# Expert outputs added by the scatter itself into one DRAM table, and the gated product kept in its PSUM bank

## The chip, the core and the metric

One core of a Trainium2 chip runs the kernel. Its engines are TensorE (PE, with PEld for its weight loads), VectorE (DVE), ScalarE (ACT), GpSimd (POOL) and SyncE (SP), each with its own instruction stream; they meet through semaphores. SP, ACT and POOL issue transfers, which 16 DMA engines carry out. The metric is the time of one execution on the device in microseconds (us), lower is better.

## The reference

A layer of a graph network for 6250 nodes of 256 values and 100000 edges, all in float32:

```
xn = layernorm(x)
x  = x + graph_attention(xn, edges) + linear_attention(xn) + bias
xn = layernorm(x)
gates, experts = top-2 of softmax(xn @ router)          # 8 experts, gates normalised
out = x + sum over the two experts e of gate_e * (silu(xn @ w1_e) * (xn @ w3_e)) @ w2_e
```

The hidden width of an expert is 682. Only the last three lines, and the x that they start from, matter to the change.

## The kernel before

The program is a row of stages with a barrier behind each: constants, projection, edges, combine, route, experts, finish. Each stage writes one instruction stream for each engine; waits on semaphores set the order, and every stream is in order.

**combine** (line 1167) runs over 50 tiles of 128 nodes, two tiles to a turn of its loop. SP loads x, the aggregated messages and the transposed nodes of a tile. POOL adds the bias to x (xb, line 1224). DVE divides the messages by their weight sums, adds xb to them (xa, line 1245), adds PE's product of the linear attention (x2, line 1259) and normalises x2 (bn_stats, bn_aggr, xn). In DVE's order the addition xa of the next tile stands ahead of xn of this one. x2 stays in SBUF for all 50 tiles (`x_after_mixing`). PE turns xn and multiplies it with the router.

**route** (1337) picks two experts for each node on DVE. POOL scatters each node's normalised row, with a tag of two words, twice into a DRAM table that is ordered by expert. The tag is 2 * node + k for the k-th choice, and the gate.

**experts** (1480) runs over blocks of 256 rows of one expert, 54 blocks with rows here, two to a turn. SP loads a block's rows and the expert's three weight matrices, ahead of their use. Each float32 operand is split in a high and a low part (ACT copies the high part, DVE or POOL subtracts it from the whole), and PE makes three products of the parts. The hidden width is worked in three groups g = 0, 1, 2, on two pairs of PSUM banks (ph1, ph3): PE makes both hidden products of a group, ACT takes SiLU of the first (s1, line 1755), DVE multiplies it with the second (h in SBUF, line 1671), ACT copies the high half of h (1758), DVE subtracts for the low half (1676), and PE multiplies both halves with w2. PE's order in a block is hidden(0), outputs(2) of the block before, hidden(1), outputs(0), the transposes of the next block, hidden(2), outputs(1); outputs(g) wait for the low half of group g. DVE scales the finished 256 rows with the gates (y, line 1655). POOL makes the low part of the next w2 (L1565), waits for y, and scatters the rows in two indirect DMAs of 128 rows of 1 KB each (line 1579) to row 2 * node + k of `expert_outputs`; filler rows carry an index out of bounds and are dropped. DVE copies a block's tags (L1648) once the scatters that last used their buffer have landed; the scaling of y waits for them too.

**finish** (1827) reads, in 13 steps of up to 512 nodes, both output rows of every node (SP), adds them and x2 (two additions on DVE), and stores the result (ACT).

## Time and profile before

| | us |
|---|---|
| median of three runs | 2482.5 |
| the three runs | 2479.5, 2482.5, 2483.99 |
| the profiled execution | 2480.17 |
| its span in the trace | 2478.3 |
| combine | 1342 to 1485 |
| experts | 1674 to 2405 |
| finish | 2420.3 to 2478.3 |

The span runs from the first to the last instruction of the profiled execution; its time of 2480.17 us is measured around it. Times in the views count from the span's start. A row of the view by windows gives the stretch, its length, then for PE, PEld, DVE, ACT and POOL the busy us (and instructions), then the clock granted to PE as a share of full speed, the mean busy share of the 16 DMA engines, and the GB/s that they moved. A row of a timeline gives start, length, engine, line, operation, output<-input, and in brackets how long the engine had been idle and for whom. The queue of an engine (POOLq, ACTq) shows its waits, drains and issues. "q10" and the like are DMA queues.

### The profile page before, as it was taken

The page shows a single profiled execution, that of the slowest core. Times are in us where ns is not written, and L with a number is a line of the kernel's source. Part 1 is how long each engine was busy: PE and PEld are TensorE (multiplying, and loading weights), DVE is VectorE, ACT ScalarE, POOL GpSimd, SP SyncE. Part 2 cuts the span into 40 slices and gives each one's busy share as a digit, 9 for nine tenths or more (in the row PEclk, how much of TensorE's full clock was granted, in tenths as well). Part 3 has the DMA queues.
Part 4 walks back from the last instruction along what each step waited for, and adds up shares of the span by engine and source line. Part 5 has one row for each costly group of instructions (what it writes and reads, how often), then busy time and mean ns, then how long its engine had stood idle before and what let it go on. Part 6 is the DMA issues. An engine that isn't in the chain of part 4 may idle for free. (4 is left out here: it accounts for less than half of the span.)

```text
span 2478.3 us, 47241 instructions
## 1 busy us (share of the span) xinstructions
PE 1988.9 (80%) x12040; PEld 1683.4 (68%) x12040; DVE 1714.0 (69%) x4490; ACT 1028.8 (42%) x2164; POOL 1290.0 (52%) x1267
## 2 busy tenths in 40 slices
PE   5999659889888888988897870008999999999970
PEld 4888546666666666666665660007999999999970
DVE  4887668877787778788776984115666676676654
ACT  3555223333333333333332441205666666666640
POOL 1333167777777777777772224732444444444440
PEclk9999868888888888888887775558999999999995
DMA  6222356666666666666673441227666566565548
GB/s 194 90 89 87 100 158 193 193 194 191 193 191 192 193 194 194 193 191 196 190 195 108 148 122 62 103 83 207 199 206 199 188 205 199 191 202 203 192 156 310
DMA packets 245483, 427.02 MB, mean 172 GB/s; under 512 B 47460, under 2 KB 157910, under 8 KB 245328
## 3 DMA queue, kind: packets, MB, share of 16 engines
q1 hardware_dynamic: 184996, 264.19, 33.4%
q0 software_dynamic: 54016, 156.13, 22.2%
q10 hardware_dynamic: 6444, 6.40, 0.7%
q8 instruction: 9, 0.15, 0.0%
q14 instruction: 18, 0.15, 0.0%
HBM read 355.23 MB, written 73.02 MB: 173 GB/s over the span
## 5 line engine op out<-in xcount | busy, mean ns | idle before, releaser
L609 POOL DMA_INDIRECT edge_G<-node_table,edge_idx x784 | 757.0, 966 | 278.7 <-issue 239.2
L873 PE MATMUL edge_O<-edge_G,edge_oh 128*128 128x264 f32 x1568 | 473.8, 465 | 0.0
L873 PEld LDWEIGHTS edge_O<-edge_G,edge_oh 128*128 128x128 f32 x1568 | 354.8, 233 | 75.4 <-issue 0.5
L1565 POOL TENSOR_TENSOR ffn_w_low<-ffn_w_whole,ffn_w_high 114x1536 fp32r<-114x1536 f32 x55 | 193.1, 3511 | 403.1 <-ACT ffn_w_high L1733 403.1
L837 PE MATMUL edge_R<-edge_erw,edge_oht 128*128 128x32 f32 x1582 | 219.9, 295 | 97.3 <-ACT edge_oht L772 97.0
L837 PEld LDWEIGHTS edge_R<-edge_erw,edge_oht 128*128 128x128 f32 x1582 | 211.7, 214 | 120.5 <-issue 75.9
L799 ACT ACTIVATE edge_weights<-edge_q 128x56 f32<-128x56 f32 x112 | 24.8, 221 | 630.0 <-DVE edge_q L702 624.4
L1733 ACT ACTIVATE ffn_w_high<-ffn_w_whole 128x1368 fp32r<-128x1368 f32 x165 | 227.8, 1380 | 7.3 <-DMA ffn_w_whole<-in_w2T 5.7
L717 DVE TENSOR_TENSOR edge_G<-edge_G,edge_weights 128x1792 f32<-128x1792 f32 x112 | 225.6, 2015 | 0.2 <-ACT edge_weights L799 0.2
L1635 DVE TENSOR_TENSOR ffn_w_low<-ffn_w_whole,ffn_w_high 128x1368 fp32r<-128x1368 f32 x110 | 174.3, 1584 | 27.7 <-ACT ffn_w_high L1733 25.5
L1676 DVE TENSOR_TENSOR ffn_h_low<-ffn_h,ffn_h_high 114x512 fp32r<-114x512 f32 x162 | 129.6, 800 | 76.1 <-ACT ffn_h_high L1758 76.1
L1771 PE MATMUL ffn_Ta<-ident,ffn_xr 128*128 128x128 f32 x112 | 17.4, 278 | 176.7 <-DMA ffn_xr<-rows_by_expert 176.7
L1758 ACT ACTIVATE ffn_h_high<-ffn_h 114x512 fp32r<-114x512 f32 x162 | 102.4, 632 | 125.6 <-DVE ffn_h L1671 125.6
L1579 POOL DMA_INDIRECT expert_outputs<-ffn_y,ffn_tags x108 | 120.7, 1118 | 41.9 <-issue 41.9
L1771 PEld LDWEIGHTS ffn_Ta<-ident,ffn_xr 128*128 128x128 f32 x112 | 13.2, 144 | 177.9 <-DMA ffn_xr<-rows_by_expert 177.9
L1387 POOL DMA_INDIRECT rows_by_expert<-route_rows,route_slot_now x100 | 98.5, 985 | 54.6 <-issue 29.9
L673 DVE TENSOR_TENSOR edge_z<-edge_G,edge_R 128x224 f32<-128x224 f32 x112 | 43.4, 387 | 117.6 <-DMA edge_G<-node_table,edge_idx 117.1
L740 DVE TENSOR_TENSOR edge_oh<-edge_iota,edge_rel 128x896 f32<-128x896 f32 x112 | 120.0, 1071 | 0.0
L772 ACT ACTIVATE edge_oht<-edge_gap,edge_one 112x896 f32<-112x896 f32 x113 | 117.7, 1042 | 3.7
L769 ACT ACTIVATE edge_gap<-edge_dstb,edge_wneg 112x896 f32<-112x896 int32 x113 | 115.9, 1026 | 0.0
L228 POOL DMA_DIRECT2D node_table<-proj_proj x50 | 27.0, 540 | 157.2 <-DVE proj_proj L279 156.9
L1224 POOL TENSOR_TENSOR comb_xb<-comb_x,comb_bias 128x256 f32<-128x256 f32 x50 | 36.4, 728 | 128.8 <-DMA comb_xT<-xn_transposed 98.2
(300 smaller groups left out, 5903.0 us busy)
## 6 DMA issues: line engine op xcount, KB each, us to landing
edge_dstb<-in_dst_cols SPq DMA_DIRECT2D x114, 448.0 KB
ffn_w_whole<-in_w1T SPq DMA_DIRECT2D x56, 684.0 KB, 6.3
ffn_w_whole<-in_w3T SPq DMA_DIRECT2D x56, 684.0 KB, 7.4
ffn_w_whole<-in_w2T SPq DMA_DIRECT2D x56, 684.0 KB
aggregate<-edge_osum SPq DMA_DIRECT2D x112, 132.0 KB
ffn_xr<-rows_by_expert SPq DMA_DIRECT2D x56, 258.0 KB, 2.7
edge_G<-node_table,edge_idx POOLq DMA_INDIRECT x784
fin_y<-expert_outputs SPq DMA_DIRECT2D x12, 1024.0 KB, 9.5
```

The source lines that it names most:

```text
L609: pool.indirect_dma_start(G[:, b, t, :], None, table, bass.IndirectOffsetOnAxis(idx[:, b, t:t + 1], 0)).then_inc(gathered[b], 16)
L717: dve.tensor_tensor(g4, g4, w_ps.rearrange("p (h t o) -> p t h o", h=H, o=1) .to_broadcast([P, ET, H, GDIM]), ALU.mult).then_inc(msg_ok[bp ...
L740: dve.tensor_tensor(oh[:, c, :, :], iota_ps.rearrange("p (o n) -> p o n", o=1).to_broadcast([P, ET, P]), rel[:, ds(g, 1), :].rearrange("p ...
L769: act.activation(gap[:, c, :], dstb[0:WINDOW, c, :], ACT.Abs, bias=wneg[0:WINDOW, ds(g, 1)]).then_inc(gap_ok[c], 1)
L772: act.activation(oht[0:WINDOW, c, :], gap[:, c, :], ACT.Relu, bias=one[0:WINDOW, 0:1], scale=-1.0).then_inc(oht_ok[c], 1)
L837: last = pe.matmul(pR[c][:, t * HT:(t + 1) * HT], oht[:, c, t * P:(t + 1) * P], erw[:, c, :], start=True, stop=True)
L873: pe.matmul(pO[c][:, 0:AGG], oh[:, c, t, :], G[:, b, t, 0:AGG], start=(t == 0), stop=False)
L1565: pool.tensor_tensor(w_low[2][:, b, :, :], w_whole[2][:, b, :, :], w_high[2][:, b, :, :].bitcast(F32), ALU.subtract).then_inc(w_low_ok[2], 1)
L1579: pool.indirect_dma_start(y_d, bass.IndirectOffsetOnAxis(tags[:, b, tt, 0:1].bitcast(I32), 0), y[:, b, tt, :], None, bounds_check=2 * NODE ...
L1635: dve.tensor_tensor(w_low[j][:, b, :, :], w_whole[j][:, b, :, :], w_high[j][:, b, :, :].bitcast(F32), ALU.subtract).then_inc(w_low_ok[j], 1)
L1676: dve.tensor_tensor(h_low[:, g, :, :], h[:, :, :], h_high[:, g, :, :].bitcast(F32), ALU.subtract).then_inc(h_low_ok[g], 1)
L1733: act.activation(w_high[j][:, b, :, :], w_whole[j][:, b, :, :], ACT.Copy).then_inc(w_high_ok[j], 1)
```

## The change

- combine stores each tile's x2 to a DRAM table `running_output` (POOL's DMA queue, 128 KB each) as soon as DVE has made it. x2 in SBUF is now a buffer of two tiles. 256 spare rows of the table are set to zero first.
- The tag of a routed row is the node's number for both choices; filler rows point at the spare rows, each at its own.
- The scatter of a block's outputs adds to the rows of `running_output` in DRAM instead of writing rows of its own. POOL issues it only after the scatters of the block before have landed. The check of bounds is gone.
- finish is one DRAM-to-DRAM transfer of the first 6250 rows to the output, issued by SP and seen as 128 pieces of 50000 bytes.
- In experts the product of SiLU and the second hidden product is written back to its PSUM bank (ph3) instead of to SBUF; ACT's copy and DVE's subtraction read it there. PE's waits before hidden() are for the low half instead of the product.

```diff
@@ -1151,20 +1151,19 @@
 def feed_forward(nc, x, xnT_d, agg_d, mix, b_out, router, w1T, w3T, w2T, ident, eps_col, zeros, out):
     E = EXPERTS
     sent_d = nc.dram_tensor("rows_by_expert", [E * CAP + BLK, SENT], F32).ap()
-    y_d = nc.dram_tensor("expert_outputs", [2 * NP, DIM], F32).ap()
+    total_d = nc.dram_tensor("running_output", [NP + BLK, DIM], F32).ap()
     with ExitStack() as outer:
         counts = outer.enter_context(nc.sbuf_tensor("counts", [P, E], F32))
-        x2 = outer.enter_context(nc.sbuf_tensor("x_after_mixing", [P, NT, DIM], F32))
         with ExitStack() as inner:
             xn = inner.enter_context(nc.sbuf_tensor("x_normalised", [P, NT, DIM], F32))
             logits = inner.enter_context(nc.sbuf_tensor("logits", [P, NT, E], F32))
-            combine(nc, x, xnT_d, agg_d, mix, b_out, router, ident, eps_col, x2, xn, logits)
+            combine(nc, x, xnT_d, agg_d, mix, b_out, router, ident, eps_col, zeros, total_d, xn, logits)
             route(nc, xn, logits, sent_d, counts)
-        experts(nc, sent_d, counts, w1T, w3T, w2T, ident, zeros, y_d)
-        finish(nc, x2, y_d, out)
-
-
-def combine(nc, x, xnT_d, agg_d, mix, b_out, router, ident, eps_col, x2, xn_kept, logits):
+        experts(nc, sent_d, counts, w1T, w3T, w2T, ident, zeros, total_d)
+        finish(nc, total_d, out)
+
+
+def combine(nc, x, xnT_d, agg_d, mix, b_out, router, ident, eps_col, zeros, total_d, xn_kept, logits):
 
 
 
@@ -1175,9 +1174,10 @@
         bias, rw, xb = sb("bias", [P, DIM]), sb("rw", [P, KC, E]), sb("xb", [P, 2, DIM])
         den, rden, gr, xa = sb("den", [P, 2, GHEADS]), sb("rden", [P, 2, GHEADS]), sb("gr", [P, 2, DIM]), sb("xa", [P, 2, DIM])
         stats, mv, sd, rs = sb("stats", [P, 2, 6]), sb("mv", [P, 2, 2]), sb("sd", [P, 2]), sb("rs", [P, 2])
-        xn, xT2 = sb("xn", [P, 2, DIM]), sb("xT2", [P, 2, KC * P])
+        xn, xT2, x2 = sb("xn", [P, 2, DIM]), sb("xT2", [P, 2, KC * P]), sb("x2", [P, 2, DIM])
         pm, pT, pl = [ps("m0"), ps("m1")], [ps("T0"), ps("T1")], [ps("l0"), ps("l1")]
-        const_in = sem("const_in")
+        const_in, spare_ok = sem("const_in"), sem("spare_ok")
+        x2_stored = sems("x2_stored")
         tile_in, biased, mixed, turned, xT2_ok, routed, lg_ok, kept = (
             sems(n) for n in ("tile_in", "biased", "mixed", "turned", "xT2", "routed", "lg", "kept"))
         den_ok, rden_ok, gr_ok, xa_ok, x2_ok, stats_ok, mv_ok, sd_ok, rs_ok, xn_ok = (
@@ -1215,6 +1215,7 @@
         @block.gpsimd
         def _(pool):
             pool.wait_ge(const_in, 32)
+            pool.dma_start(total_d[NP:NP + BLK, :].rearrange("(t p) n -> p t n", p=P), zeros[:, 0:2 * DIM].rearrange("p (t n) -> p t n", t=2)).then_inc(spare_ok, 16)
 
             @turns(pool, TURNS)
             def _(i):
@@ -1222,6 +1223,11 @@
                     pool.wait_ge(tile_in[b], 48 * i + 48)
                     pool.wait_ge(xa_ok[b], i)
                     pool.tensor_tensor(xb[:, b, :], xt[:, b, :], bias[:, :], ALU.add).then_inc(biased[b], 1)
+                    pool.wait_ge(x2_ok[b], i + 1)
+                    pool.dma_start(total_d[ds((2 * i + b) * P, P), :], x2[:, b, :]).then_inc(x2_stored[b], 16)
+            pool.wait_ge(spare_ok, 16)
+            for b in range(2):
+                pool.wait_ge(x2_stored[b], 16 * TURNS)
 
         @block.vector
         def _(dve):
@@ -1253,9 +1259,10 @@
             def _(i):
                 for b in range(2):
                     following, more = other(i, b, 1), exists(i, b, 1)
-                    x2_t = x2[:, ds(2 * i + b, 1), :].rearrange("p o n -> p (o n)")
+                    x2_t = x2[:, b, :]
                     dve.wait_ge(xa_ok[b], i + 1)
                     dve.wait_ge(mixed[b], i + 1)
+                    dve.wait_ge(x2_stored[b], 16 * i)
                     dve.tensor_tensor(x2_t, xa[:, b, :], pm[b][:, 0:DIM], ALU.add).then_inc(x2_ok[b], 1)
                     if more:
                         weight_sums(*following)
@@ -1369,7 +1376,7 @@
         def _(pool):
             pool.iota(iota_i[:, :], [[1, E]], base=0, channel_multiplier=0).then_inc(counted, 1)
             pool.iota(node_i[:, :], [[P, NT]], base=0, channel_multiplier=1).then_inc(counted, 1)
-            pool.iota(code[:, :, :], [[2 * P, NT], [1, 2]], base=0, channel_multiplier=2).then_inc(counted, 1)
+            pool.iota(code[:, :, :], [[P, NT], [0, 2]], base=0, channel_multiplier=1).then_inc(counted, 1)
             pool.memset(ones[:, :], 1.0).then_inc(counted, 1)
 
             pool.memset(upper[:, :], 1.0).then_inc(tri, 1)
@@ -1477,7 +1484,7 @@
             pe.matmul(p_rank[:, 0:NT * E], upper[:, :], every, start=True, stop=True).then_inc(ranked, 1)
 
 
-def experts(nc, sent_d, counts, w1T, w3T, w2T, ident, zeros, y_d):
+def experts(nc, sent_d, counts, w1T, w3T, w2T, ident, zeros, total_d):
 
 
 
@@ -1495,7 +1502,7 @@
         w_low = [sb(f"w_low{j}", [p, 2, n, m], F32R) for j, (p, n, m) in enumerate(shapes)]
         xr, tags, y = sb("xr", [P, 2, TB, SENT]), sb("tags", [P, 2, TB, 2]), sb("y", [P, 2, TB, DIM])
         x_high, x_low = sb("x_high", [P, 2, KC, BLK], F32R), sb("x_low", [P, 2, KC, BLK], F32R)
-        s1, h = sb("s1", [HW, 2, 2, BLK]), sb("h", [HW, 2, BLK])
+        s1 = sb("s1", [HW, 2, 2, BLK])
         h_high, h_low = sb("h_high", [HW, 3, 2, BLK], F32R), sb("h_low", [HW, 3, 2, BLK], F32R)
         J = NP // BLK
         ENTRIES = NBLK + 2
@@ -1557,7 +1564,7 @@
             pool.iota(cap_i[:, :], [[CAP, E]], base=0, channel_multiplier=0).then_inc(counted, 1)
             pool.iota(step_i[:, :], [[BLK, J]], base=0, channel_multiplier=0).then_inc(counted, 1)
             pool.iota(blk_i[:, :], [[1, ENTRIES]], base=0, channel_multiplier=0).then_inc(counted, 1)
-            pool.iota(filler[:, :, DIM:DIM + 1].bitcast(I32), [[0, TB], [0, 1]], base=2 * NP, channel_multiplier=0).then_inc(counted, 1)
+            pool.iota(filler[:, :, DIM:DIM + 1].bitcast(I32), [[P, TB], [0, 1]], base=NP, channel_multiplier=1).then_inc(counted, 1)
 
             def low_output_weights(i, b):
 
@@ -1574,10 +1581,12 @@
                     low_output_weights(*following(i, b))
                     pool.wait_ge(y_ok[b], TB * i + TB)
                     hold(pool)
+                    pool.wait_ge(stored[1 - b], 16 * TB * (i + b))
+                    hold(pool)
                     for tt in range(TB):
 
-                        pool.indirect_dma_start(y_d, bass.IndirectOffsetOnAxis(tags[:, b, tt, 0:1].bitcast(I32), 0),
-                                                y[:, b, tt, :], None, bounds_check=2 * NODES - 1, oob_is_err=False).then_inc(stored[b], 16)
+                        pool.indirect_dma_start(total_d, bass.IndirectOffsetOnAxis(tags[:, b, tt, 0:1].bitcast(I32), 0),
+                                                y[:, b, tt, :], None, compute_op=ALU.add).then_inc(stored[b], 16)
             for b in range(2):
                 pool.wait_ge(stored[b], filled * (16 * TB))
                 hold(pool)
@@ -1667,13 +1676,13 @@
                         q, nq = banks_of(i, b, g)
                         dve.wait_ge(s_ok[q], nq + 1)
 
-                        dve.wait_ge(h_low_ok[(g - 1) % 3], s + (g > 0))
-                        dve.tensor_tensor(h[:, :, :].rearrange("p c n -> p (c n)"), s1[:, q, :, :].rearrange("p c n -> p (c n)"),
+                        dve.tensor_tensor(ph3[q][0:HW, :], s1[:, q, :, :].rearrange("p c n -> p (c n)"),
                                           ph3[q][0:HW, :], ALU.mult).then_inc(h_ok[g], 1)
                         if g == 0 and exists(*before):
                             gated_rows(*before)
                         dve.wait_ge(h_high_ok[g], s + 1)
-                        dve.tensor_tensor(h_low[:, g, :, :], h[:, :, :], h_high[:, g, :, :].bitcast(F32), ALU.subtract).then_inc(h_low_ok[g], 1)
+                        dve.tensor_tensor(h_low[:, g, :, :].rearrange("p c n -> p (c n)"), ph3[q][0:HW, :],
+                                          h_high[:, g, :, :].rearrange("p c n -> p (c n)").bitcast(F32), ALU.subtract).then_inc(h_low_ok[g], 1)
 
                         if g == 1:
                             low_rows(*after)
@@ -1755,7 +1764,7 @@
                         act.activation(s1[:, q, :, :].rearrange("p c n -> p (c n)"), ph1[q][0:HW, :], ACT.Silu).then_inc(s_ok[q], 1)
                         act.wait_ge(h_ok[g], s + 1)
                         act.wait_ge(used[g], s)
-                        act.activation(h_high[:, g, :, :], h[:, :, :], ACT.Copy).then_inc(h_high_ok[g], 1)
+                        act.activation(h_high[:, g, :, :].rearrange("p c n -> p (c n)"), ph3[q][0:HW, :], ACT.Copy).then_inc(h_high_ok[g], 1)
                         if g == 1:
                             high_rows(*after)
                         high_weights(*after, g)
@@ -1809,60 +1818,32 @@
                     s = 2 * i + b
                     pe.wait_ge(x_low_ok[b], i + 1)
 
-                    pe.wait_ge(h_ok[1], s)
+                    pe.wait_ge(h_low_ok[1], s)
                     hidden(i, b, 0)
                     if exists(*preceding(i, b)):
                         outputs(*preceding(i, b), 2)
-                    pe.wait_ge(h_ok[2], s)
+                    pe.wait_ge(h_low_ok[2], s)
                     hidden(i, b, 1)
                     pe.wait_ge(y_ok[1 - b], TB * (i + b))
                     outputs(i, b, 0)
                     transposes(*following(i, b))
-                    pe.wait_ge(h_ok[0], s + 1)
+                    pe.wait_ge(h_low_ok[0], s + 1)
                     hidden(i, b, 2)
                     outputs(i, b, 1)
             outputs(last_turn, 1, 2)
 
 
-def finish(nc, x2, y_d, out):
-
-    W = 4
-    whole = NODES // (W * P)
-    steps = [(W * j, W, P) for j in range(whole)]
-    steps += [(r // P, 1, min(P, NODES - r)) for r in range(whole * W * P, NODES, P)]
+def finish(nc, total_d, out):
     with ExitStack() as ctx:
         sb, ps, sem, sems, hold = tools(nc, ctx, "fin")
-        B = 3
-        yt, ys = sb("y", [P, B, W, 2, DIM]), sb("ys", [P, B, W, DIM])
-        y_in, sum_ok, done, stored = (sems(n, B) for n in ("y_in", "sum", "done", "stored"))
+        copied = sem("copied")
         block = ctx.enter_context(nc.Block())
 
         @block.sync
         def _(sp):
-            for j, (t, w, n) in enumerate(steps):
-                b, u = j % B, j // B
-                sp.wait_ge(sum_ok[b], u)
-                sp.dma_start(yt[0:n, b, 0:w, :, :], y_d[2 * t * P:2 * (t * P + (w - 1) * P + n), :]
-                             .rearrange("(w p k) d -> p w k d", w=w, k=2)).then_inc(y_in[b], 16)
-
-        @block.vector
-        def _(dve):
-            for j, (t, w, n) in enumerate(steps):
-                b, u = j % B, j // B
-                dve.wait_ge(y_in[b], 16 * u + 16)
-                dve.wait_ge(stored[b], 16 * u)
-                dve.tensor_tensor(ys[0:n, b, 0:w, :], yt[0:n, b, 0:w, 0, :], yt[0:n, b, 0:w, 1, :], ALU.add).then_inc(sum_ok[b], 1)
-                dve.wait_ge(sum_ok[b], u + 1)
-                dve.tensor_tensor(ys[0:n, b, 0:w, :], ys[0:n, b, 0:w, :], x2[0:n, t:t + w, :], ALU.add).then_inc(done[b], 1)
-
-        @block.scalar
-        def _(act):
-            for j, (t, w, n) in enumerate(steps):
-                b, u = j % B, j // B
-                act.wait_ge(done[b], u + 1)
-                act.dma_start(out[t * P:t * P + (w - 1) * P + n, :].rearrange("(w p) d -> p w d", w=w), ys[0:n, b, 0:w, :]).then_inc(stored[b], 16)
-            for b in range(B):
-                act.wait_ge(stored[b], 16 * ((len(steps) + B - 1 - b) // B))
+            rows = [a.rearrange("n d -> (n d)").rearrange("(p m) -> p m", p=P) for a in (out, total_d[0:NODES, :])]
+            sp.dma_start(rows[0], rows[1]).then_inc(copied, 16)
+            sp.wait_ge(copied, 16)
 
 
 def kernel(**inputs):
```

## Rows read from the trace of the kernel before

**Rows 1.** View by windows: combine, experts, finish, and the finish's middle.

```profile
1342.00:1485.00 143.00, 117.82 (x500) 97.72 (x500) 121.63 (x447) 55.81 (x200) 36.41 (x50) 0.74 0.46 136
1674.00:2405.00 731.00, 718.16 (x6052) 717.20 (x6052) 493.63 (x652) 439.51 (x545) 310.02 (x161) 0.99 0.62 199
2420.30:2478.30 58.00, 0.00 (x0) 0.00 (x0) 30.25 (x26) 0.00 (x0) 0.00 (x0) 0.50 0.90 331
2426.00:2472.00 46.00, 0.00 (x0) 0.00 (x0) 29.31 (x24) 0.00 (x0) 0.00 (x0) 0.50 1.02 377
```

**Rows 2.** View of waits, 1780 to 2400 us: total us, times, longest.

```profile
POOL ffn_w_low L1565 <- ACT ffn_w_high L1733: 312.6, 47, 6.7
...
```

**Rows 3.** The chain that ended last: its first piece after issue.

```profile
2420.34 5.55 DMA fin_y<-expert_outputs
...
```

**Rows 4.** DMA view: queue of the stores, finish; loads of combine, us to landing.

```profile
q10 hardware_dynamic: 6444, 6.40, 26.8%
...
comb_x<-in_x SPq DMA_DIRECT2D x49, 128.0 KB, 2.0
```

**Rows 5.** One line's instructions (L1833, finish): ACT's queue leaves its last wait.

```profile
L1833 ACTq COMPARE_BRANCH  x1: 38/38/38, 2477.5 to 2477.5; - x1
```

**Rows 6.** Timeline of combine: the first bias addition, and one later tile.

```profile
1342.85 0.72 POOL L1224 TENSOR_TENSOR comb_xb<-comb_x,comb_bias 128x256 f32<-128x256 f32 x1 [30.60 <-DMA comb_rw<-in_router]
1343.68 0.42 DVE L1245 TENSOR_TENSOR comb_xa<-comb_gr,comb_xb 128x256 f32<-128x256 f32 x1 [1.79 <-POOL comb_xb L1224]
...
1403.87 0.73 POOL L1224 TENSOR_TENSOR comb_xb<-comb_x,comb_bias 128x256 f32<-128x256 f32 x1 [2.29 <-DMA comb_xT<-xn_transposed]
...
1405.15 0.42 DVE L1245 TENSOR_TENSOR comb_xa<-comb_gr,comb_xb 128x256 f32<-128x256 f32 x1
1405.86 0.42 DVE L1259 TENSOR_TENSOR x_after_mixing<-comb_xa,comb_m 128x256 f32 x1
```

**Rows 7.** Timeline of the projection stage: stores on POOL behind a DVE copy.

```profile
107.33 0.49 DVE L279 COPY proj_proj<-proj_P 128x320 f32<-128x320 f32 x1
...
108.48 0.54 POOL L228 DMA_DIRECT2D node_table<-proj_proj  x1 [2.85 <-DVE proj_proj L279]
109.08 0.54 POOL L229 DMA_DIRECT2D right_scores<-proj_proj  x1
...
114.63 0.54 POOL L225 DMA_DIRECT2D xn_transposed<-proj_xT  x1 [0.37 <-issue]
```

**Rows 8.** Tile view of x2: ns min/median/max, first and last start.

```profile
L1259 DVE TENSOR_TENSOR x_after_mixing<-comb_xa,comb_m x50: 408/420/423, 1345.0 to 1479.1; 128x256 f32 x46, 128x256 f32<-128x256 f32 x4
```

**Rows 9.** Line view: POOL's drain ending the projection, ACT's drain ending combine.

```profile
L154 POOLq DRAIN  x1: 3412/3412/3412, 278.0 to 278.0; - x1
...
L1172 ACTq DRAIN  x1: 208/208/208, 1484.0 to 1484.0; - x1
```

**Rows 10.** Groups by line and shape, 1780 to 2400 us: busy us, mean ns.

```profile
L1676 DVE TENSOR_TENSOR ffn_h_low<-ffn_h,ffn_h_high 114x512 fp32r<-114x512 f32 x141 | 113.0, 802 | 65.6 <-ACT ffn_h_high L1758 65.6
...
L1671 DVE TENSOR_TENSOR ffn_h<-ffn_s,ffn_h3a 114x512 f32<-114x512 f32 x71 | 48.8, 688 | 51.2 <-ACT ffn_s L1755 50.0
```

**Rows 11.** Timelines of POOL, DVE and PE around one block of experts.

```profile
2179.15 3.51 POOL L1565 TENSOR_TENSOR ffn_w_low<-ffn_w_whole,ffn_w_high 114x1536 fp32r<-114x1536 f32 x1 [6.60 <-ACT ffn_w_high L1733]
...
2184.47 1.18 POOL L1579 DMA_INDIRECT expert_outputs<-ffn_y,ffn_tags  x1 [0.30 <-issue]
2192.36 3.51 POOL L1565 TENSOR_TENSOR ffn_w_low<-ffn_w_whole,ffn_w_high 114x1536 fp32r<-114x1536 f32 x1 [6.71 <-ACT ffn_w_high L1733]
...
2182.23 0.98 DVE L1676 TENSOR_TENSOR ffn_h_low<-ffn_h,ffn_h_high 114x512 fp32r<-114x512 f32 x1
...
2193.88 0.69 DVE L1671 TENSOR_TENSOR ffn_h<-ffn_s,ffn_h3a 114x512 f32<-114x512 f32 x1 [2.17 <-ACT ffn_s L1755]
...
2184.02 0.28 PE L1776 MATMUL ffn_ya<-ffn_w_high,ffn_h_high 114*128 114x256 f32 x1
```

**Rows 12.** Tile view of the tags: landing of the 108 scatters.

```profile
DMA to landing us min/median/max: 2.1/5.2/7.1
```

## What the change will do to the time

> **What bounds the kernel now.** I read the busy time by stretch first, because the mean shares of a program with six stages say little. Three stretches matter here [rows 1]. In the expert stage (1674 to 2405 us) TensorE is busy 718 of 731 us at clock 0.99. The view of waits for 1780 to 2400 us has nine rows and none belongs to PE (the first is POOL's [rows 2]): POOL, ACT and DVE wait for someone there, PE for nobody, so TensorE's own work sets that stage. In the combining stage (1342 to 1485 us) DVE has most of the work, 121.6 of 143 us. In the finish (2420.3 to 2478.3 us) the DMA engines are busy for 0.90 of the stretch and 1.02 in its middle, at 377 GB/s; the chain that ended last begins there and never leaves it [rows 3]. The finish is a pure transfer stage of 58.0 us: 6.4 MB are written [rows 4] and, two rows for each node, twice that read. The reader should see that an edit inside the expert stage is free as long as PE stays fed, that DVE's order in the combining stage has no reserve, and that the finish is worth 58 us in all.
>
> **The finish.** It loses 13 loads, 26 DVE additions and 13 stores and gets one DRAM-to-DRAM transfer of 6.4 MB. Of the 58.0 us nothing is kept but the ends: 2.0 us from the issue of a small transfer to its landing [rows 4], and 0.8 us from the last landing (ACT leaves its wait at 2477.5) to the end of the span [rows 5]. Between them stands the volume. No transfer of the trace has DRAM at both ends, so I bound it. Low: the engines pass 6.4 MB once at the 377 GB/s of the finish's middle [rows 1], 17.0 us. High: each byte crosses DRAM twice, once read and once written, and the 377 GB/s is what all crossings share: 12.8 MB, 34.0 us. I take the high end, since every transfer behind the 377 GB/s crosses DRAM exactly once. New finish: 2.0 + 34.0 + 0.8 = 36.8 us, so **-21.2 us** (at the low end -38.2).
>
> A page gives a price for this copy. The Trainium skill (DMA: Bandwidth & Descriptors, section "Latency and other measured facts") calls 207 to 214 GB/s per direction the full rate of copies between HBM tensors; as an estimate from that page, 6.4 MB would take 30 us and the whole sum would fall by 4 us. No run so far shows such a copy.
>
> **The combining stage.** Each of its 50 tiles now ends with a store of 128 KB on POOL's queue, and POOL holds it with a wait for DVE's x2. Behind that waiting instruction on POOL stands the bias addition of the next tile (L1224), and DVE needs that before its own addition xa (L1245), after which come xn and the next x2 in DVE's order. Before, POOL adds the bias as soon as the tile's loads land, 1403.87 us in the tile shown, and its result lies ready when DVE comes to it at 1405.15 [rows 6]. Now a ring closes: x2, store, bias, xa, x2.
>
> Its length from rows. From DVE's end to POOL's store: in the first stage POOL issues stores of the same form (a DRAM address made from the loop register, held by a DVE result); DVE ends at 107.33 + 0.49 = 107.82 and POOL's store begins at 108.48 [rows 7], 0.66 us. The store holds POOL for 0.54 us, and the next instruction follows 0.06 us later within a turn and 0.37 us later across the loop's end [rows 7]. The bias addition takes 0.73 us [rows 6], the hand-over to DVE 0.11 us (the stage's first addition: POOL ends at 1343.57, DVE starts at 1343.68 [rows 6]). From the start of xa to the end of the next x2 it is 1405.86 + 0.42 - 1405.15 = 1.13 us [rows 6], rounded to 1.1. Sum: 0.66 + 0.54 + 0.06 + 0.73 + 0.11 + 1.1 = 3.20 us for the first tile of a turn and 3.51 across the loop's end, mean 3.35. Today x2 starts 50 times between 1345.0 and 1479.1 us [rows 8], 2.74 us a tile. 49 x (3.35 - 2.74) = **+29.9 us**. DVE's other work between x2 and xa is at most 2.74 - 1.1 = 1.6 us today and fits in the 2.1 us that POOL needs there, so it adds nothing.
>
> Smaller terms. The store of zeros into the spare rows stands ahead of the first bias addition: 0.54 + 0.06 = **+0.6 us**. DVE's new wait for the store of two tiles ago costs nothing: it lands 2.0 us after its issue [rows 4], and two tiles are over 6 us. The loads on SP wait for xa and the product of PE, two tiles ahead, and get more time than before. At the stage's end POOL now drains after DMAs of its own. That took 3.4 us after the first stage's stores [rows 9]. From the last x2's end at 1479.5 the stage now ends with ACT's drain at 1484.2, 4.7 us later [rows 9]; POOL's way is 0.66 + 2.0 + 3.4 = 6.1 us: **+1.4 us**. The changed pattern of the iota in routing costs nothing (same shape).
>
> **The product in PSUM.** Per block it changes three DVE products, three DVE subtractions and three ACT copies, 162 of each in all. The subtraction goes from two SBUF operands (802 ns) to one in PSUM (the product itself, 688 ns, is the nearest row) [rows 10]; ACT's copy reads PSUM, as its SiLU does already. The product now writes PSUM, which no DVE row shows; below it costs its 688 ns, and above I bound it by what the chain has to spare, 0.81 us in the tightest group: the low half of group 0 ends at 2183.21 and PE starts on it at 2184.02 [rows 11]. All of it hides behind PE: **0**. Were PE to wait, each 0.1 us lost on group 0 would cost 54 x 0.1 = 5 us. The wait taken from DVE was for DVE's own earlier subtraction. PE's waits for the low half in place of the product are met already: the output products ahead of them in PE's order waited for the same semaphores.
>
> **The accumulating scatter.** 108 scatters of 128 rows now add in DRAM, and POOL waits for the block before. Behind that wait stand the two scatters and the low half of the next output weights (L1565), for which PE would wait. The block before was issued 13.2 us earlier (2179.15 to 2192.36 is one block) and lands after 5.2 us in the median, 7.1 at most [rows 11, 12]; before L1565 POOL idles 6.7 us. What an accumulating write costs no row shows. Below: as a plain one, 0. Above: DVE's tag copy for the next block (L1648) needs the landing too, DVE's next step behind it starts at 2193.88, 9.4 us after the second scatter's issue at 2184.47, and its chain has 0.81 us to spare: a landing up to 10.2 us is free [rows 11], twice today's median, and each us beyond it costs 54 us. The DMA engines have room for a second pass over 12.7 MB: their share is 0.62 [rows 1]. I take **0** in the loop, and **+1.0 us** once for the last scatter's later landing, half the 2.1 us that a scatter without traffic needs [rows 12]. POOL's drain behind it stays.
>
> **The sum.** -21.2 + 29.9 + 0.6 + 1.4 + 1.0 = +11.7 us on the profiled execution's 2480.17 us: 2491.9 us. That execution lies 2.3 us under the median of the runs shown (2482.5), so I forecast **2494.2 us**, 0.5% slower. 0.2% (5 us) is about what a measurement here can tell from no change.
>
> **The rivals.**
> *The copy counts its bytes once.* The volume then takes 17.0 us: 2494.2 - 17.0 = 2477.2 us, 0.2% below the median. For it: the engines, at 1.02 busy, not DRAM, may be what holds the finish at 377 GB/s. Against it: nothing in the trace has moved DRAM to DRAM. Chance 0.2.
> *POOL's store fits.* This one ends faster. If POOL makes the store's address ahead of the wait, the 0.66 us can shrink to a bare hand-over, 0.11 us [rows 6]. With no price for the loop's end the ring is then 2.65 us, shorter than today's 2.74 us a tile; the 29.9 us fall away and the kernel takes 2464 us. It decides at a ring of 3.11 us: there the stage adds 49 x 0.37 = 18.2 us, just what the other terms give back. Against it: the store of the first stage, the same form in the same kind of loop, begins 0.66 us late. Chance 0.1.
> *The scatter stalls the blocks.* If an accumulating scatter lands after 11.2 us instead of 5.2, the tags come 1 us late in each of 54 blocks: 2494.2 + 54 = 2548 us. For it: every row is read as well as written; against: room of a factor of two. Chance 0.17.
> *The forecast*, 0.53; its own range 2487 to 2502 (the ring 0.1 us either way, the copy 30 to 36 us).
>
> **Numbers.** Faster by over 0.2%: the second rival and a third of the first, 0.17. Within 0.2%: the rest of the first and the forecast's lowest end, 0.18. Slower: 0.65. The range runs from 2474 us (below the first rival) to 2516 us (a scatter 0.4 us too late); left out are most of the second rival and of the third, 0.2.
>
> **What would show it.** Right: x2 starts 3.3 us apart, DVE waits before xa for POOL's bias addition about 50 times, and POOL's store begins 0.6 to 0.7 us after x2; PE still waits for nobody in the expert stage; the copy takes 30 to 36 us. Wrong: xa without a wait; a copy under 25 us; waits of PE on low halves or low weights, or of DVE before L1648's successors, with scatters landing after 10 us.

## The result and the profile after

The changed kernel takes 2504.8 us in the median (four runs, 2501.9 to 2506.7), before 2482.3 us: the ratio is 1.0088, 95% interval 1.0074 to 1.0102. The profiled execution took 2506.7 us, its span is 2505.1 us, 26.8 us more than before. I cut both spans at SP's first load of a stage (in the finish its first transfer); route begins at its first work and so takes in the set-up of the expert stage:

| us | before | after | difference | forecast |
|---|---|---|---|---|
| up to combine | 1337.6 | 1336.4 | -1.3 | 0 |
| combine | 147.5 | 173.1 | +25.7 | +31.9 |
| route | 189.2 | 189.4 | +0.1 | 0 |
| experts | 746.1 | 783.1 | +37.0 | +1.0 |
| finish | 58.0 | 23.2 | -34.8 | -21.2 |

The view by windows for the same three stretches (combine, experts, finish), which answers to [rows 1]:

```profile
1336.36:1509.47 173.11, 143.74 (x500) 116.95 (x500) 122.14 (x450) 55.22 (x202) 65.58 (x101) 0.59 0.51 155
1698.83:2481.93 783.10, 724.59 (x6052) 717.87 (x6052) 550.04 (x652) 430.46 (x545) 386.44 (x163) 0.98 0.67 187
...
2481.93:2505.10 23.17, 0.00 (x0) 0.00 (x0) 0.00 (x0) 0.00 (x0) 0.00 (x0) 0.50 0.82 276
```

DVE's work in combine is what it was, 122 us, in a stage that is a sixth longer, so DVE waits there now. In the experts PE does the same work in 37 us more, so it waits too. The finish has no engine's work left.

**Combine.** The timeline of DVE and POOL for one tile, from one x2 to the next, which answers to [rows 6]:

```profile
1401.99 0.42 DVE L1266 TENSOR_TENSOR comb_x<-comb_xa,comb_m 128x256 f32<-128x256 f32 x1
...
1403.10 0.56 POOL L1227 DMA_DIRECT2D running_output<-comb_x  x1 [1.90 <-DVE comb_x L1266]
...
1403.68 0.73 POOL L1225 TENSOR_TENSOR comb_xb<-comb_x,comb_bias 128x256 f32<-128x256 f32 x1
...
1404.52 0.42 DVE L1251 TENSOR_TENSOR comb_xa<-comb_gr,comb_xb 128x256 f32<-128x256 f32 x1 [0.67 <-POOL comb_xb L1225]
...
1405.19 0.41 DVE L1266 TENSOR_TENSOR comb_x<-comb_xa,comb_m 128x256 f32<-128x256 f32 x1
```

The ring is there, link by link: x2 ends at 1402.41, the store begins 0.69 us later and takes 0.56, the bias addition follows after 0.02 and takes 0.73, the hand-over is 0.11, and xa to the end of the next x2 is 1.08 us. POOL's 1.90 us of idle time stand before the store, DVE's 0.67 before xa. The tile view of x2, which answers to [rows 8]:

```profile
L1266 DVE TENSOR_TENSOR comb_x<-comb_xa,comb_m x50: 411/416/423, 1343.6 to 1501.0; 128x256 f32<-128x256 f32 x50
```

157.4 us for 49 intervals are 3.21 us a tile, 2.74 before.

**Experts.** The view of waits for 1800 to 2460 us, which answers to [rows 2]:

```profile
POOL running_output L1588 <- DVE ffn_y L1664: 68.7, 29, 2.4
...
DVE ffn_tags L1657 <- DMA running_output<-ffn_y,ffn_tags: 60.7, 48, 2.4
...
PEld ffn_ya L1785 <- DVE ffn_y L1664: 30.0, 29, 1.7
...
PE ffn_ya L1785 <- DVE ffn_y L1664: 13.1, 9, 1.5
```

TensorE, which waited for nobody, now waits for DVE, and DVE waits for the scatter's landing before it copies the tags. The tile view of the tags (ns min/median/max; the last line answers to [rows 12]):

```profile
L1588 POOL DMA_INDIRECT running_output<-ffn_y,ffn_tags x108: 1547/1556/3007, 1734.7 to 2470.6; - x108
L1657 DVE COPY ffn_tags<-ffn_xr x55: 160/2049/3524, 1704.0 to 2463.6; 128x4 int32<-128x4 int32 x55
...
DMA to landing us min/median/max: 3.7/6.8/7.8
```

The accumulating scatter lands after 6.8 us, not 5.2. That is far below the 10.2 us that I had called free. But the copy of 512 words, 0.16 us before, takes 2.05 us in the median: more than half of the copies are stretched. The timelines of POOL, DVE and ACT show by what, over two blocks, which answer to [rows 11]:

```profile
2379.39 3.51 POOL L1572 TENSOR_TENSOR ffn_w_low<-ffn_w_whole,ffn_w_high 114x1536 fp32r<-114x1536 f32 x1 [4.05 <-ACT ffn_w_high L1742]
2385.26 1.56 POOL L1588 DMA_INDIRECT running_output<-ffn_y,ffn_tags  x1 [2.36 <-DVE ffn_y L1664]
2387.13 1.55 POOL L1588 DMA_INDIRECT running_output<-ffn_y,ffn_tags  x1 [0.30 <-issue]
2394.27 3.51 POOL L1572 TENSOR_TENSOR ffn_w_low<-ffn_w_whole,ffn_w_high 114x1536 fp32r<-114x1536 f32 x1 [5.59 <-ACT ffn_w_high L1742]
2397.94 2.72 POOL L1588 DMA_INDIRECT running_output<-ffn_y,ffn_tags  x1 [0.16 <-issue]
2400.96 1.55 POOL L1588 DMA_INDIRECT running_output<-ffn_y,ffn_tags  x1 [0.30 <-issue]
2406.59 3.51 POOL L1572 TENSOR_TENSOR ffn_w_low<-ffn_w_whole,ffn_w_high 114x1536 fp32r<-114x1536 f32 x1 [4.08 <-ACT ffn_w_high L1742]
...
2381.00 1.93 DVE L1657 COPY ffn_tags<-ffn_xr 128x4 int32<-128x4 int32 x1 [2.34 <-DMA running_output<-ffn_y,ffn_tags]
2382.84 0.68 DVE L1679 TENSOR_TENSOR ffn_h3a<-ffn_s,ffn_h3a 114x512 f32<-114x512 f32 x1
...
2394.06 0.17 DVE L1657 COPY ffn_tags<-ffn_xr 128x4 int32<-128x4 int32 x1 [0.52 <-DMA running_output<-ffn_y,ffn_tags]
2394.85 0.69 DVE L1679 TENSOR_TENSOR ffn_h3b<-ffn_s,ffn_h3b 114x512 f32<-114x512 f32 x1 [0.62 <-ACT ffn_s L1764]
...
2397.44 1.78 DVE L1644 TENSOR_TENSOR ffn_w_low<-ffn_w_whole,ffn_w_high 128x1368 fp32r<-128x1368 f32 x1 [0.27 <-ACT ffn_w_high L1742]
...
2407.56 2.57 DVE L1657 COPY ffn_tags<-ffn_xr 128x4 int32<-128x4 int32 x1 [1.71 <-DMA running_output<-ffn_y,ffn_tags]
2410.04 0.68 DVE L1679 TENSOR_TENSOR ffn_h3a<-ffn_s,ffn_h3a 114x512 f32<-114x512 f32 x1
...
2394.22 0.60 ACT L1764 ACTIVATE ffn_s<-ffn_h1b 114x512 f32<-114x512 f32 x1
...
2407.41 0.60 ACT L1764 ACTIVATE ffn_s<-ffn_h1a 114x512 f32<-114x512 f32 x1 [0.91 <-PE ffn_h3a L1787]
```

The copy that starts at 2381.00, inside POOL's subtraction (to 2382.90), ends at 2382.93. The one at 2407.56 ends at 2410.13, POOL's subtraction at 2410.10. The one at 2394.06 starts 0.21 us ahead of POOL's and takes 0.17. So a copy that starts during POOL's subtraction is held until that has ended. Something alike happens to POOL: its first scatter at 2397.94 meets DVE's weight subtraction, which ends at 2399.22, and takes 2.72 us instead of 1.56. The landing is later by that, and the tag copy that waits for it, at 2407.56, is held. In the whole stage a held copy follows in all 22 blocks whose scatter met DVE so, and in 10 of the 31 others.

What costs time is the hold and not the wait for the landing. Behind the copy stands the product of the next block's first group, and it needs ACT's SiLU too. At 2394.06 DVE has waited 0.52 us for the landing, but its copy is over at 2394.23 and the SiLU only at 2394.82: nothing is lost. At 2407.56 the SiLU is over at 2408.01, and the product starts at 2410.04, 2.03 us later. Over the stage, 31 held copies have a product behind them, and it starts 2.0 to 2.9 us after its SiLU. Had each of these copies taken 0.17 us, it would have ended at most 0.44 us after the SiLU, 3 us in all 31 blocks. In the blocks without a hold the SiLU always ended after the copy.

The Trainium skill (SBUF — State Buffer, section "SBUF: two separate sides") states a rule for it: DVE, in a two-port mode or with two SBUF inputs (the latter only against a GpSimd instruction that reads SBUF), and GpSimd share one pair of SBUF ports, and whichever starts first keeps it for its whole instruction. The ends of the held copies, 0.03 us behind POOL's in both blocks, agree; the trace doesn't show in which mode the copy runs.

**Finish.** The DMA view has one line for the copy (KB, us from issue to landing):

```profile
out_x<-running_output SPq DMA_DIRECT2D x1, 6250.0 KB, 22.4
```

Without the 2.0 us of a small transfer [rows 4], 6.4 MB took 20.4 us, 314 GB/s: nearer to the low bound of 17.0 us than to the 34.0 us that I took.

### The profile page after: what moved, and what is told of

It reads as the page before. It is cut to its first block and busy times, and to the rows that moved or that the text cites. A ratio compares the mean times of both kernels' runs of the same rounds, so it can differ in the third digit from the quotient of the medians.

```text
span 2505.1 us, 47162 instructions
## 1 busy us (share of the span) xinstructions
PE 2023.5 (81%) x12040; PEld 1704.5 (68%) x12040; DVE 1737.7 (69%) x4464; ACT 1018.4 (41%) x2164; POOL 1385.9 (55%) x1318
## 5 line engine op out<-in xcount | busy, mean ns | idle before, releaser
L1588 POOL DMA_INDIRECT running_output<-ffn_y,ffn_tags x108 | 193.7, 1793 | 95.8 <-DVE ffn_y L1664 75.2
L1657 DVE COPY ffn_tags<-ffn_xr 128x4 int32<-128x4 int32 x55 | 85.8, 1559 | 66.2 <-DMA running_output<-ffn_y,ffn_tags 66.2
L1785 PE MATMUL ffn_ya<-ffn_w_high,ffn_h_high 114*128 114x256 f32 x324 | 93.8, 289 | 33.3 <-DVE ffn_y L1664 13.1
L1767 ACT ACTIVATE ffn_h_high<-ffn_h3a 114x512 fp32r<-114x512 f32 x81 | 48.5, 599 | 140.2 <-DVE ffn_h3a L1679 140.2
```

The costliest lines, as they stand in the source:

```text
L1588: pool.indirect_dma_start(total_d, bass.IndirectOffsetOnAxis(tags[:, b, tt, 0:1].bitcast(I32), 0), y[:, b, tt, :], None, compute_op=ALU.ad ...
```

## The experiments

All runs in one table. Stages as above; "block" is the mean distance of POOL's subtractions of the output weights (54 of them, from the timeline); "held" counts tag copies of over 1 us, "met" scatter issues of over 2 us, of 108. Ratios stand to the kernel before on the same chip, whose medians were 2483.1 us (first four runs), 2486.1 (next four) and 2486.7 (last four).

| | us, median | ratio, interval | combine and route | experts | finish | block | held | met |
|---|---|---|---|---|---|---|---|---|
| before | 2482.3 | | 336.7 | 746.1 | 58.0 | 13.19 | 0 | 0 |
| after | 2504.8 | 1.0088, 1.0074-1.0102 | 362.4 | 783.1 | 23.2 | 13.83 | 32 | 22 |
| e1 | 2482.0 | 0.999, 0.9977-1.0002 | 363.6 | 752.5 | 23.1 | 13.25 | 4 | 27 |
| e2 | 2471.7 | 0.9951, 0.9932-0.9969 | 365.0 | 748.3 | 22.8 | 13.19 | 0 | 27 |
| e3 | 2482.0 | 0.9993, 0.9981-1.0004 | 345.1 | 779.5 | 24.0 | 13.77 | 30 | 24 |
| e4 | 2449.0 | 0.9855, 0.9839-0.9872 | 342.7 | 746.6 | 23.8 | 13.19 | 0 | 27 |
| e5 | 2488.4 | 1.0005, 0.999-1.002 | 338.5 | 748.9 | 58.2 | 13.19 | 0 | 0 |
| e6 | 2489.9 | 1.0015, 1.0005-1.0025 | 337.3 | 750.2 | 57.9 | 13.26 | 3 | 24 |
| e7 | 2506.1 | 1.0088, 1.0064-1.0113 | 362.7 | 777.6 | 23.3 | 13.73 | 30 | 25 |
| e8 | 2495.6 | 1.0038, 1.0027-1.005 | 362.8 | 770.8 | 23.0 | 13.61 | 17 | 5 |
| e9 | 2473.3 | 0.9951, 0.9934-0.9967 | 363.2 | 747.6 | 23.3 | 13.19 | 0 | 27 |
| e10 | 2469.3 | 0.9935, 0.9917-0.9952 | 340.7 | 746.4 | 46.1 | 13.19 | 0 | 27 |
| e11 | 2448.1 | 0.9852, 0.9834-0.987 | 343.6 | 746.1 | 23.2 | 13.19 | 0 | 27 |
| e12 | 2449.8 | 0.9847, 0.9828-0.9865 | 345.3 | 747.6 | 23.2 | 13.19 | 0 | 26 |

**e1: the scatter writes instead of adding.**

```diff
-    ... y[:, b, tt, :], None, compute_op=ALU.add).then_inc(stored[b], 16)
+    ... y[:, b, tt, :], None).then_inc(stored[b], 16)
```

> The changed kernel with a plain write in place of the accumulating one, same rows, same wait for the block before; the output then holds only the last write to each row. First theory (the accumulating scatter takes longer to issue and to land; DVE's copy of the tags waits for the landing, slides under POOL's subtraction and is held until that ends): issue back to about 1.0 to 1.1 us, landing back to 5.2 us, no long tag copy, experts back from 783 to about 746 us, the kernel near 2468 us. Rival (the product kept in PSUM delays the chain behind PE): experts stay near 783 us, the kernel near 2505 us. Rival (the added wait of POOL for the block before): the same, 2505 us.

The expert stage came back to 752.5 us, 30.6 of the 37.0 us; the landing to 5.3 us in the median, the issue to 0.99 us. Four copies are still held, where none was expected. The time fell less than expected, to 2482 us: in the profiled execution, 2488 us, the stages up to combine, which the edit doesn't touch, took 1347.1 us, 10.7 more than in the changed kernel's. I can't say why, and judge by the stage. All three changes of the scatter (issue, landing, adding) are undone here at once; e2 parts them from the copy.

**e2: the tags are copied later**, in DVE's order behind the first group's low half of their own block, when their buffer's scatters have long landed.

```diff
-keep_tags(0, 0)
...
+    if g == 0:
+        keep_tags(i, b)
...
-    if g == 2:
-        keep_tags(*after)
-    else:
+    if g < 2:
         low_weights(*after, g)
```

> The changed kernel with DVE's copy of a block's tags moved from the end of the block before to behind the first low half of its own block, when the scatter that it waits for is 13 us old. First theory (tag copy late, then held by POOL's subtraction): experts back to 746 to 750 us although the scatter still accumulates and lands as late as before, the kernel near 2469 us. Rival (the accumulating writes load the DMA engines or hold POOL so that weights come late): experts stay near 783 us, the kernel near 2505 us.

As expected. The tile view of e2:

```profile
L1588 POOL DMA_INDIRECT running_output<-ffn_y,ffn_tags x108: 1547/1558/3009, 1735.7 to 2436.1; - x108
L1657 DVE COPY ffn_tags<-ffn_xr x54: 157/159/164, 1720.4 to 2421.1; 128x4 int32<-128x4 int32 x54
...
DMA to landing us min/median/max: 3.8/7.6/9.2
```

The scatters issue as slowly as in the changed kernel and land later still, at 7.6 us, and 27 issues meet DVE, yet the stage is back at 748.3 us and a block at 13.19. So neither the issue, nor the landing, nor the second pass over DRAM costs this stage time by itself; only DVE's copy behind the landing does.

**e3: POOL's bias addition of the next tile ahead of the wait for x2 and the store.**

```diff
+add_bias(0, 0)
...
     for b in range(2):
-        pool.wait_ge(tile_in[b], 48 * i + 48)
-        pool.wait_ge(xa_ok[b], i)
-        pool.tensor_tensor(xb[:, b, :], xt[:, b, :], bias[:, :], ALU.add).then_inc(biased[b], 1)
+        if exists(i, b, 1):
+            add_bias(*other(i, b, 1))
         pool.wait_ge(x2_ok[b], i + 1)
         ...
```

The three lines taken out are now the body of `add_bias`.

> The changed kernel with POOL's bias addition of the next tile put ahead of its wait for x2 and the store, in the combining stage. First theory (the ring x2, store, bias, xa, x2 sets the tile): x2 starts 2.7 to 2.8 us apart again in place of 3.2, the stage loses 20 to 23 us, the kernel near 2482 us. Rival (the stores crowd the loads of the next tiles): 3.1 to 3.2 us a tile as before, the kernel near 2505 us.

The time is as expected, 2482.0 us; the stage falls a little short of it. The tile view of x2 in e3:

```profile
L1272 DVE TENSOR_TENSOR comb_x<-comb_xa,comb_m x50: 406/420/423, 1343.3 to 1483.1; 128x256 f32<-128x256 f32 x50
```

That is 2.85 us a tile, with the store still on POOL, where 2.7 to 2.8 were expected, and combine and route gain 17.3 us, where 20 to 23 were. So most of the cost was the order on POOL and not the store. What is left of it, 0.1 us a tile here and 0.05 in e4 (2.78), has no cause shown.

**e4: both, e2 and e3.**

> Both moves together, tag copy later and bias first; computes the reference. If both first theories hold and the two stages do not touch each other, the gains add: 2505 - 36 - 22 = 2447 us, faster than the kernel before by 35 us, which is what the copy at the end gives. If either falls, 2469 or 2482 us.

As expected, the two gains add up. The whole kernel with both moves, nothing left out, is 1.45% faster than before, 34.2 us: about the finish's gain, without the two waits.

**e5: before, with the product kept in PSUM alone.**

```diff
-    dve.tensor_tensor(h[:, :, :]..., s1..., ph3[q][0:HW, :], ALU.mult)
+    dve.tensor_tensor(ph3[q][0:HW, :], s1..., ph3[q][0:HW, :], ALU.mult)
...
```

DVE's subtraction, ACT's copy and PE's waits follow, as in the change.

> The kernel before with one part of the change alone: the product of SiLU and gate is kept in its PSUM bank. If this part is neutral, as the prediction had it, the time is that of before (2482 us) and TensorE waits for nobody in the expert stage. The rival: writing the product to PSUM or reading it there lengthens the chain product, copy, subtraction; at 0.1 us lost on group 0 in each of 54 blocks the time would be 2487 to 2488 us, at 0.7 us (the whole 37 us that the expert stage lost) 2519 us.

The time alone can't exclude the small rival, since the interval reaches 1.002, which is 5 us. The trace can: a block takes 13.19 us as before, and no wait of PE is in the view of waits for 1780 to 2400 us. The product takes 696 ns to PSUM, 688 to SBUF; the subtraction from PSUM 688, from SBUF 800; ACT's copy 600 and 632.

**e6: before, with POOL's wait for the block before alone.**

```diff
     pool.wait_ge(y_ok[b], TB * i + TB)
     hold(pool)
+    pool.wait_ge(stored[1 - b], 16 * TB * (i + b))
+    hold(pool)
```

> The kernel before with POOL's wait for the landing of the scatters of the block before, and nothing else. If that wait is met long before POOL comes to it (scatters land after 5 to 7 us, a block takes 13.2 us), the time is that of before, 2482 us. The rival: the wait holds POOL, the next low half of the output weights comes late and TensorE waits for it; at half of the lost 37 us the time would be about 2500 us.

A ratio of 1.0015 with an interval above 1: nearly neutral. But the scatters, with an unchanged operation, now meet DVE's subtraction in 24 of 108 issues instead of none, and three copies are held. The wait was always met, by 2.4 us or more, yet the first scatter starts 0.16 us later behind y (median 1.02 us, 0.86 before) and the second 0.2 us later behind the first. That this shift alone makes them meet wasn't tried.

**e7: the tag copy as a bitwise OR.**

```diff
-    dve.tensor_copy(tags..., xr...)
+    dve.tensor_tensor(tags..., xr..., xr..., ALU.bitwise_or)
```

> The changed kernel, in which DVE copies the tags by a bitwise OR of the words with themselves instead of a copy; its place and its wait for the landing stay. It tells the two halves of the tag theory apart: the copy begins late (1.2 us of waiting for the landing in a block) and is then held until POOL's subtraction of the low output weights ends (1.56 us in the mean instead of 0.16). If the hold belongs to the copy's form and is what costs the time, the OR takes about 0.2 us, the expert stage shrinks to about 750 us and the time is 2470 to 2480 us. If the late landing alone costs the time, or if the OR is held as the copy is, it stays at 2495 to 2505 us; the OR's own duration in the trace tells which of these two it is.

It decides nothing, since the OR is held just as the copy is. POOL's and DVE's timelines:

```profile
2089.50 3.50 POOL L1572 TENSOR_TENSOR ffn_w_low<-ffn_w_whole,ffn_w_high 114x1536 fp32r<-114x1536 f32 x1 [4.04 <-ACT ffn_w_high L1742]
...
2090.49 2.53 DVE L1657 TENSOR_TENSOR ffn_tags<-ffn_xr 128x4 int32<-128x4 int32 x1 [1.73 <-DMA running_output<-ffn_y,ffn_tags]
```

The OR ends at 2093.02, POOL's subtraction at 2093.00. The form of the copy isn't the cause; an operation with two SBUF inputs is held in the same way.

**e8: the changed kernel with the product back in SBUF**, e5's edit reversed.

> The changed kernel with the product of SiLU and gate back in SBUF, as before. If the loss of the expert stage is all the scatter's (the late tags), the time stays at 2505 us. The rival: the product in PSUM is part of the loss, by making DVE's chain longer where the tags come late; then the time falls, by 18 us to 2487 us if half of the loss is its own. It can also rise: the subtraction from SBUF is 0.11 us longer than the one from PSUM, three times a block, and behind a late tag copy nothing hides that; 54 blocks x 0.11 us are 6 us, 2511 us.

The stage gained 12.3 us, which the first theory excluded: the PSUM part, neutral in e5, makes a third of the loss where the tags are late. With it 32 copies are held, without it 17. e8's POOL and DVE around one scatter:

```profile
2116.05 3.52 POOL L1572 TENSOR_TENSOR ffn_w_low<-ffn_w_whole,ffn_w_high 114x1536 fp32r<-114x1536 f32 x1 [5.67 <-ACT ffn_w_high L1742]
2119.71 1.84 POOL L1588 DMA_INDIRECT running_output<-ffn_y,ffn_tags  x1
...
2118.20 1.92 DVE L1685 TENSOR_TENSOR ffn_h_low<-ffn_h,ffn_h_high 114x512 fp32r<-114x512 f32 x1
2120.04 1.57 DVE L1644 TENSOR_TENSOR ffn_w_low<-ffn_w_whole,ffn_w_high 128x1368 fp32r<-128x1368 f32 x1
```

The subtraction of two SBUF operands is itself held by POOL's, so DVE comes to its weights at 2120.04, behind POOL's scatter, which is issued in 1.84 us. In the changed kernel the subtraction from PSUM isn't held, DVE's weights start ahead of the scatter (2397.44 and 2397.94 in the block shown above), and the scatter's issue takes 2.7 us. The counts of "met", 5 against 22, fit this reading; it wasn't tried by itself.

**e9: the tag copy on ACT**, at the end of ACT's block, with the same wait for the landing (two copies: node number, gate).

```diff
...
+    act.wait_ge(x_in[b], 16 * i + 16)
+    act.wait_ge(stored[b], 16 * TB * i)
+    act.activation(tags[:, b, :, 0:1].bitcast(I32), xr[:, b, :, DIM:DIM + 1].bitcast(I32), ACT.Copy)
+    act.activation(tags[:, b, :, 1:2], xr[:, b, :, DIM + 1:SENT], ACT.Copy)
...
```

> The changed kernel, with the tag copy on ACT instead of DVE: two copies (node number, gate) at the end of ACT's block, behind its copy of the output weights and behind the same wait for the landing. It starts no earlier than the copy on DVE did (that one started 7.0 us after the second scatter's issue in the median; POOL's subtraction, which ACT's copy of the weights releases, starts after 7.1 us), but DVE no longer waits for the landing in its own order and no copy of DVE can meet POOL's subtraction. If the hold by POOL's subtraction is the loss (32 of 55 copies held, 82 us in all), ACT's copies take well under 0.5 us each, a block is back at 13.2 to 13.3 us (13.83 in the changed kernel) and the time is 2470 to 2480 us. If the later landing alone is the loss, the tags come no earlier than now, and the time stays at 2500 to 2505 us.

The result is what was expected if the hold is the loss. POOL's and ACT's timelines in e9:

```profile
2107.47 3.51 POOL L1572 TENSOR_TENSOR ffn_w_low<-ffn_w_whole,ffn_w_high 114x1536 fp32r<-114x1536 f32 x1 [4.27 <-ACT ffn_w_high L1733]
...
2108.29 0.20 ACT L1749 ACTIVATE ffn_tags<-ffn_xr 128x2 int32<-128x2 int32 x1 [0.90 <-DMA running_output<-ffn_y,ffn_tags]
2108.40 0.19 ACT L1750 ACTIVATE ffn_tags<-ffn_xr 128x2 f32<-128x2 f32 x1
```

ACT waits 0.90 us for the landing and copies in the middle of POOL's subtraction, in 0.2 us. The tags come as late as DVE's would without the hold, and the stage takes 747.6 us. So late tags alone are harmless. e9 also takes the wait for the landing out of DVE's order; that this isn't where the gain comes from is read from the changed kernel's own trace, where the wait could have delayed the products by 3 us in all and the hold delays each by 2.0 us or more.

**e10: e4 with the final copy issued twice.**

```diff
     sp.wait_ge(copied, 16)
+    sp.dma_start(rows[0], rows[1]).then_inc(copied, 16)
+    sp.wait_ge(copied, 32)
```

> Both repairs (the tag copy moved into its own block, the bias addition ahead of the store), and the final copy issued a second time behind the first, to the same place; the output is unchanged. With both repairs and one copy the time was 2449.0 us. The difference is the price of one copy alone: by the prediction, which counted each byte twice at 377 GB/s, 34 us of volume and 2 us of issue and landing, 2485 us; by a count of each byte once, 17 us and 2 us, 2468 us; by the landing of 22.4 to 23.1 us seen so far, 2472 us.

The time is 2469.3 us, 20.3 more than e4's median; in the traces the finish takes 46.1 us instead of 23.2 to 23.8, so 22 to 23 us for a copy. 36 us is excluded.

**e11: e4 with the copy in two halves, on SP and on ACT.**

> Both repairs, with the final copy split in two halves, one issued by SP and one by ACT. If the 16 DMA engines or DRAM set the copy's rate, the halves share it and the time stays at 2449 us. If one queue's stream of pieces sets it (the engines' share was 0.82 in the finish, not 1), two queues bring it to the 17 us that 6.4 MB need at 377 GB/s, some 3 to 4 us less: 2445 us.

The time is 2448.1 us and the finish 23.2, both the same. One queue isn't what limits the copy.

**e12: e4 with the product back in SBUF.**

> Both repairs, with the product of SiLU and gate back in SBUF. Taking the PSUM part out of the changed kernel gained some 12 us, but there the tags were late and copies were held (17 of 55 instead of 32). If the PSUM part costs time only through the moment at which the scatter meets DVE's subtraction, and so through late tags, it costs nothing here, where the tags have a block's time to spare: 2449 us, as with both repairs. If it costs time by itself, this kernel is faster, by up to 12 us: 2437 us.

The time is 2449.8 us, the same as with both repairs. Without late tags the PSUM part is neutral here too.

## Why the prediction was right and wrong

The forecast, 2494.2 us, was 10.6 us low. That it came so near is luck: by the table of stages the finish came out 13.6 us better than forecast, combine 6.2 better and the experts 36.0 worse.

**The finish** was worth 34.8 us, not 21.2. The failed step is the choice of the high end for the copy: that each byte shares the 377 GB/s with its own second crossing. A copy takes 20.4 us behind the fixed 2.0, nearer to the low end; e10, which pays for a second copy, excludes the 36 us, and what does set the rate stays open (not the queue, by e11). The Trainium skill (DMA: Bandwidth & Descriptors, section "Latency and other measured facts"), whose 207 to 214 GB/s (copies of 128 x 16 KiB tiles) gave 30 us as an estimate, differs from the 314 GB/s measured here, and the measurement decides. The first rival was right about this term and wrong about the kernel, since the scatter took more than the copy gave.

**The combining ring** was right link by link; its first-turn sum was 3.20 us and the chip shows 3.21. Mis-sized was the mean with the loop's end: I charged 0.37 us there from the first stage's row, and no such gap shows (3.21 us is the mean over both). So +23.3 us, not +29.9. e3 confirms the cause for three quarters of it (17.3 us). The end of the stage cost 2.5 us, not 1.4; the zero store shows no cost.

**The PSUM product** is neutral alone (e5) and with the tags out of the way (e12), as forecast. The term still fails in the merged change: there it costs 12.3 us (e8). The counts of met scatters (22 with it, 5 without) point to the moment at which DVE and POOL meet; that this is the cause isn't shown.

**The accumulating scatter** is the term that failed: 0 in the loop was forecast, +34 came (54 blocks of 0.64 us), with 3 more at the stage's ends. The failed step is "a landing up to 10.2 us is free". I bounded the landing by DVE's next step behind the tag copy, and left out that the copy must start before POOL's subtraction, which stood in my own rows at 2192.36, 7.89 us behind the second scatter's issue [rows 11]. In that block of the kernel before, DVE's copy stands here:

```profile
2191.54 0.16 DVE L1648 COPY ffn_tags<-ffn_xr 128x4 int32<-128x4 int32 x1
```

It starts 0.82 us ahead of POOL's subtraction, and that was the whole margin. The changed kernel's longer issues put the second scatter nearer to the next subtraction: 7.84 to 7.93 us before it in the kernel before, 7.13 in the median after, and 5.63 in the second block shown above, where the first issue met DVE's subtraction (2400.96 to 2406.59). The landing needs 6.8, so 0.3 us are left in the median and nothing in such a block. On average a held copy costs about 1.1 us: 54 x (13.83 - 13.19) / 32, and 1.0, 1.3 and 1.0 in e7, e8 and e3 by the same division. The third rival named the place, DVE's tag copy, but with a landing of 11.2 us and 1 us in every block. The wait for the block before is nearly harmless (e6), as forecast.

**The signs** I named came on both sides. Of a right forecast there are x2 about 3.2 us apart, DVE waiting for the bias (44 times) and the store 0.69 us behind x2; of a wrong one a copy under 25 us and PE waiting, with scatters landing after 6.8 us and not after 10.

## What to carry to other kernels

When a wait gets later, the free time ends not at the next use of its result but at the first moment when the waiting instruction meets another engine's long one; read which long DVE and GpSimd instructions stand in the next few us. Where a late small step threatens a chain, move it to where its wait has long been met, or to an engine that the long one doesn't hold (ACT in e9). A store put on an engine's queue also delays the compute that stands behind it: put the addition that others need ahead of the store's wait.

## What the runs showed of the hardware

- A DVE copy of 128 x 4 words, or an OR of the same size, that starts during a GpSimd subtraction of 114 x 1536 ends 0.02 to 0.03 us after it: up to 3.5 us instead of 0.16. ACT's copies of the same words take 0.2 us during it.
- An accumulating scatter's issue on GpSimd that starts during a DVE subtraction of 128 x 1368 with two SBUF inputs takes 2.7 us in the median instead of 1.56, and ends 1.4 to 1.5 us after that subtraction (22 issues in the changed kernel).
- An accumulating indirect scatter of 128 rows of 1 KB takes 1.56 us to issue and 6.8 us to land in the median (6.6 to 7.7 in the other runs that add); a plain one 1.00 and 5.2.
- A DRAM-to-DRAM copy of 6.4 MB lands after 22.1 to 23.2 us, and two queues with half each leave the finish at 23.2 us.
